# Down projection in split f32r products, with weights loaded into the places of their low parts

### What does this kernel compute?

```python
def reference(x, w_aq, w_ak, w_av, w_ao, w_gate, w_up, w_down):
    xn = _layernorm(x, axis=-1)
    return x + _L0_attn_ref(xn, w_aq, w_ak, w_av, w_ao) + _L0_ffn_ref(xn, w_gate, w_up, w_down)

def _L0_attn_ref(x, w_aq, w_ak, w_av, w_ao):
    q = _rope(jnp.einsum('bim,ghmd->bghid', x, w_aq))
    k = _rope(jnp.einsum('bim,gmd->bgid', x, w_ak))
    v = jnp.einsum('bim,gmd->bgid', x, w_av)
    s = jnp.einsum('bghid,bgjd->bghij', q * D_HEAD ** -0.25, k * D_HEAD ** -0.25)
    p = jax.nn.softmax(s - 1e30 * (i < j), axis=-1)
    o = jnp.einsum('bghij,bgjd->bghid', p, v)
    return jnp.einsum('bghid,ghdm->bim', o, w_ao)

def _L0_ffn_ref(x, w_gate, w_up, w_down):
    h = jax.nn.silu(jnp.einsum('bsh,hi->bsi', x, w_gate)) * jnp.einsum('bsh,hi->bsi', x, w_up)
    h_sparse = _sparsify_2to4(h)          # of each 4 neighbours, the 2 of largest magnitude stay
    return jnp.einsum('bsi,ih->bsh', h_sparse, w_down)
```

### What was edited?

The down projection's weights and activations are split as the other operands are, and `project_down` becomes three f32r matmuls per tile. The new `hidden_high` casts the high part on ScalarE (into the place of `mag`), the new `hidden_low` subtracts the low part on VectorE in place of `hid`, each in two halves per call. Weights are no longer staged: each is loaded into the buffer of its low part and the subtraction is done in place (gate and up, whose order changes in the split, are loaded into the places of `wd_hi` and of `inv_row`). `heads_t` and `ot_lo` share a place. Key, value, query-0, gate and up weights are split in smaller pieces, the pieces are spread anew over VectorE and GpSimd, the 18 + 4 warm-up matmuls become 18 + 2 + 2, the products of the first batch are ordered so that those with low parts come last, and the written orders of all engines are rearranged. `gate_and_up` treats the first batch as `project` does. The core of the diff:

```diff
-    K_W, Q0_W, GATE0_W, UP0_W, V_W, Q1_W, Q2_W, O0_W, UP1_W, Q3_W, GATE1_W, O1_W, O2_W, O3_W = range(14)
-    QUERY_W, HEADS_W = [Q0_W, Q1_W, Q2_W, Q3_W], [O0_W, O1_W, O2_W, O3_W]
-    GATE_W, UP_W = [GATE0_W, GATE1_W], [UP0_W, UP1_W]
-    LOADS = [K_W, O0_W, Q0_W, GATE0_W, UP1_W, UP0_W, Q2_W, Q1_W, V_W, GATE1_W, O2_W, Q3_W, O1_W, O3_W]
-    HI_ON_SCALAR = [K_W, O0_W, Q0_W, GATE0_W, UP1_W, UP0_W, Q1_W, Q2_W, V_W, GATE1_W, O2_W, Q3_W, O1_W, O3_W]
-    LO_ON_VECTOR = [K_W, GATE0_W, V_W]
-    LO_ON_POOL = [O0_W, Q0_W, UP0_W, Q1_W, O2_W, GATE1_W, Q2_W, Q3_W, UP1_W, O1_W, O3_W]
-
-    IN_STAGE, IN_WD_0, IN_WD_1, IN_INV_0, IN_INV_1, IN_MAG, IN_HID, IN_HEADS, IN_P1 = range(9)
-    PLACE_OF = {K_W: IN_P1, Q0_W: IN_HID, GATE0_W: IN_WD_0, UP0_W: IN_WD_1, V_W: IN_STAGE, Q1_W: IN_INV_0,
-                Q2_W: IN_INV_1, O0_W: IN_HEADS, UP1_W: IN_MAG, Q3_W: IN_STAGE, GATE1_W: IN_WD_0, O1_W: IN_STAGE,
-                O2_W: IN_WD_1, O3_W: IN_STAGE}
+    K0_W, K1_W, V0_W, V1_W, Q00_W, Q01_W, Q1_W, Q2_W, Q3_W, O0_W, O1_W, O2_W, O3_W, D0_W, D1_W, GATE0_W, UP0_W, GATE1_W, UP1_W = range(19)
+    GATE00_W, GATE01_W, UP00_W, UP01_W, GATE10_W, GATE11_W, UP10_W, UP11_W = range(19, 27)
+    KEY_W, VALUE_W, HEADS_W, DOWN_W = [K0_W, K1_W], [V0_W, V1_W], [O0_W, O1_W, O2_W, O3_W], [D0_W, D1_W]
+    QUERY_W = [[Q00_W, Q01_W], [Q1_W, Q1_W], [Q2_W, Q2_W], [Q3_W, Q3_W]]
+    GATE_W, UP_W = [[GATE00_W, GATE01_W], [GATE10_W, GATE11_W]], [[UP00_W, UP01_W], [UP10_W, UP11_W]]
+    HI_ON_SCALAR = [K0_W, V0_W, K1_W, GATE00_W, Q00_W, Q01_W, GATE01_W, UP00_W, UP01_W, V1_W, GATE11_W,
+                    GATE10_W, Q1_W, D0_W, UP10_W, O0_W, UP11_W, Q2_W, O1_W, Q3_W, O3_W, D1_W, O2_W]
+    LO_ON_VECTOR = [K0_W, V0_W, Q00_W, Q01_W, O0_W, Q2_W, Q3_W, O3_W, D1_W]
+    LO_ON_POOL = [K1_W, GATE00_W, GATE01_W, UP00_W, UP01_W, Q1_W, GATE11_W, GATE10_W, V1_W, UP10_W, O1_W,
+                    D0_W, UP11_W, O2_W]
+
...
-        wd = sb("wd", [P, A, R, M])
+        wd_hi, wd_lo = sb("wd_hi", [P, A, R, M], F32R), sb("wd_lo", [P, A, R, M], F32R)
+        wk_raw, wv_raw = sb("wk_raw", [P, G, KC, D], over="wk_lo"), sb("wv_raw", [P, KC, G, D], over="wv_lo")
+        wq_raw, wo_raw = sb("wq_raw", [P, G, H, KC, D], over="wq_lo"), sb("wo_raw", [P, G, H, M], over="wo_lo")
+        wd_raw = sb("wd_raw", [P, A, R, M], over="wd_lo")
...
+        ot_hi, ot_lo = sb("ot_hi", [P, TT, H, P], F32R), sb("ot_lo", [P, TT, H, P], F32R, over="heads_t")
         hid = sb("hid", [P, R, T])
         mag = sb("mag", [P, R, T])
+        hid_hi, hid_lo = sb("hid_hi", [P, R, T], F32R, over="mag"), sb("hid_lo", [P, R, T], F32R, over="hid")
+        gate_raw = [sb("gate_raw0", [P, W_FREE], over="wd_hi"), sb("gate_raw1", [P, W_FREE], over="inv_row")]
+        placed["second_half"] = placed["wd_hi"] + 4 * W_FREE
+        up_raw = [sb("up_raw0", [P, W_FREE], over="second_half")]
+        placed["second_half"] = placed["inv_row"] + 4 * W_FREE
+        up_raw.append(sb("up_raw1", [P, W_FREE], over="second_half"))
...
-            def load_down():
-                pieces_gone(sp, IN_WD_0)
-                pieces_gone(sp, IN_WD_1)
-                sp.dma_start(wd[:], w_down.rearrange("(a p r) m -> p a r m", a=A, r=R)).then_inc(wd_loaded, 16)
-
             def first_batch():
+                load_x(0)
+                load(K0_W)
+                load_tables()
+                load(V0_W)
+                load(K1_W)
+                load(GATE0_W)
                 load_identity()
-                load_x(0)
-                load(K_W)
-                load_tables()
+                load(Q00_W)
+                load(Q01_W)
+                load(UP0_W)
+                load_x(2)
+                load(V1_W)
+                load(GATE1_W)
+                load(UP1_W)
+                load(Q1_W)
+                load_x(1)
+                load(D0_W)
+                load_x(3)
                 load(O0_W)
-                load(Q0_W)
-                load(GATE0_W)
-                load(UP1_W)
-                load(UP0_W)
+                load(D1_W)
+                load(O1_W)
                 load(Q2_W)
-                load_x(2)
-                load(Q1_W)
-                load(V_W)
-                load_x(1)
-                load_x(3)
-                load(GATE1_W)
+                load(Q3_W)
+                spread_inverses(0, 0)
+                load(O3_W)
                 load(O2_W)
-                load(Q3_W)
-                load_down()
-                spread_inverses(0, 0)
-                load(O1_W)
                 spread_inverses(0, 1)
-                load(O3_W)
                 spread_inverses(0, 2)
 
...
+                _, raw, hi, lo = pieces[k]
+                piece_high(pool, k)
+                pool.tensor_tensor(lo, raw, hi.bitcast(F32), ALU.subtract).then_inc(pool_split, 1)
...
             def split_hi(k):
-                _, _, raw, hi, _ = pieces[k]
-                piece_loaded(act, k)
+                load, raw, hi, _ = pieces[k]
+                act.wait_ge(weight_loaded[load], 16)
+                if k in DOWN_W:
+                    for half in (GATE_W, UP_W)[DOWN_W.index(k)][0]:
+                        piece_split(act, half)
...
+            def hidden_high(it, a, tiles=range(TT)):
+                n = it * A + a
+                act.wait_ge(kept_ready, n + 1)
+                for t in tiles:
+                    rows = slice(t * P, (t + 1) * P)
+                    act.copy(hid_hi[:, :, rows], hid[:, :, rows]).then_inc(kept_hi_ready, 1)
...
+                _, raw, hi, lo = pieces[k]
+                piece_high(dve, k)
+                dve.tensor_tensor(lo, raw, hi.bitcast(F32), ALU.subtract).then_inc(vec_split, 1)
...
+            def hidden_low(it, a, tiles=range(TT)):
+                n = it * A + a
+                for t in tiles:
+                    dve.wait_ge(kept_hi_ready, n * TT + t + 1)
+                    rows = slice(t * P, (t + 1) * P)
+                    dve.tensor_tensor(hid_lo[:, :, rows], hid[:, :, rows], hid_hi[:, :, rows].bitcast(F32), ALU.subtract
+                                      ).then_inc(down_ready, 1)
...
             def small_tables():
+                dve.wait_ge(ident_loaded, 16)
...
             def first_batch():
                 fill_warm()
                 variances(0)
+                small_tables()
                 inverse_roots(0)
                 normalize(0)
-                split_lo(K_W)
+                split_lo(K0_W)
+                split_lo(V0_W)
                 xt_low(0)
-                small_tables()
+                split_lo(Q00_W)
+                split_lo(Q01_W)
                 rotate_keys(0)
-                split_lo(GATE0_W)
                 rotate_queries(0, 0)
                 variances(1)
-                split_lo(V_W)
                 hidden(0, 0, (0, 1))
                 maxima(0, 0)
                 rotate_queries(0, 1)
                 invert_sums(0, 0)
                 p_low(0, 0, (0,))
+                split_lo(O0_W)
                 values_low(0)
...
             def batch(it):
                 normalize(it)
                 maxima(it - 1, 3)
-                p_low(it - 1, 2, (0,))
+                p_low(it - 1, 2, (0, 1))
                 xt_low(it)
                 compare_members(it - 1, 1)
-                p_low(it - 1, 2, (1, 2))
+                scale_heads(it - 1, 2, (0,))
+                p_low(it - 1, 2, (2,))
                 rotate_keys(it)
-                scale_heads(it - 1, 2, (0,))
-                invert_sums(it - 1, 3)
                 scale_heads(it - 1, 2, (1,))
                 rotate_queries(it, 0)
-                p_low(it - 1, 3)
+                p_low(it - 1, 3, (0,))
+                invert_sums(it - 1, 3)
+                p_low(it - 1, 3, (1, 2))
                 maxima(it, 0, (0,))
                 keep_two_of_four(it - 1, 1)
                 maxima(it, 0, (1,))
+                hidden_low(it - 1, 1)
+                scale_heads(it - 1, 3, (0,))
                 rotate_queries(it, 1)
                 hidden(it, 0, (0,))
...
-            def project(it, use, hi, lo):
+            def project(it, use, hi, lo, pieces_of):
 
                 for i in range(2):
                     bank_free(it, use + i)
+                    if isinstance(it, int):
+                        heads = [(c, h) for h in range(2) for c in range(KC)]
+                        piece_high(pe, pieces_of[i])
+                        for c, h in heads:
+                            pe.matmul(pj[i][:, h * T:(h + 1) * T], hi(c, 2 * i + h), xt_hi[:, c],
+                                      start=(c, h) == (0, 0), stop=False, skip_group_check=True)
+                        wait_count(pe, xt_ready, it, KC, KC)
+                        for c, h in heads:
+                            pe.matmul(pj[i][:, h * T:(h + 1) * T], hi(c, 2 * i + h), xt_lo[:, c],
+                                      start=False, stop=False, skip_group_check=True)
+                        piece_split(pe, pieces_of[i])
+                        for c, h in heads:
```

(126 more changed lines are left out.)

323 lines of the change are left out of this document (158 added, 165 removed).

### What did one profiled run look like?

One profiled execution on the slowest core, in us unless ns is written; L12 is line 12 of the kernel. 1 busy time (PEld: TensorE's weight loads), 2 busy tenths in 40 slices (PEclk: granted clock), 3 DMA queues, 4 the chain that ended last, 5 costly groups with the idle time before them and its releaser, 6 DMA issues.

```text
span 305.2 us, 6126 instructions
## 1 busy us (share of the span) xinstructions
PE 292.0 (96%) x2109; PEld 270.5 (89%) x2109; DVE 246.9 (81%) x459; ACT 206.3 (68%) x484; POOL 147.5 (48%) x115
## 2 busy tenths in 40 slices
PE   8579899999999999999999999999999999999896
PEld 2468788999998999999999999999999999999794
DVE  3899897959979587978979677987988767997945
ACT  3789968869446877568465886668464886848441
POOL 1697998393591536035391615234292534335030
PEclk9979999999999999999999999999999999999999
DMA  7993452023030010122030020132030001120231
GB/s 218 346 311 102 168 141 81 1 71 70 5 71 2 1 55 18 39 69 62 9 71 0 0 51 20 34 71 52 19 71 0 0 25 46 34 71 26 48 71 35
DMA packets 23247, 19.72 MB, mean 65 GB/s; under 512 B 3008, under 2 KB 21952, under 8 KB 23232
## 3 DMA queue, kind: packets, MB, share of 16 engines
q1 hardware_dynamic: 23232, 19.53, 24.1%
HBM read 18.22 MB, written 1.31 MB: 64 GB/s over the span
## 4 chain that ended last, share of the span: by engine, by line
PE 78%; DVE 13%; DMA 6%; issue 2%; ACT 1%; POOL 0%; SPq 0%; DVEq 0%
PE banks L1005 20%; PE banks L1007 19%; PE banks L1006 19%; PE banks L1170 8%; PE banks L1121 6%; PE banks L1084 4%; DMA inv_row<-inverse_rows 3%; DMA inverse_rows<-row_inv_t 2%; DVE rot L737 1%; DVE rot L738 1%; DVE qt L739 1%; DMA x_sb<-in_L_attn_x_dram 1%; DVE p L694 1%; DVE wv_lo L680 1%; DVE neg_max L757 1%
## 5 line engine op out<-in xcount | busy, mean ns | idle before, releaser
L374 POOL TENSOR_TENSOR qt<-qt,rot 128x512 f32<-128x512 f32 x32 | 41.0, 1287 | 57.6 <-DVE qt L739 57.6
L391 POOL TENSOR_TENSOR ot_lo<-heads_t,ot_hi 128x512 fp32r<-128x512 f32 x30 | 38.6, 1288 | 40.6 <-ACT ot_hi L512 40.6
L772 DVE TENSOR_TENSOR pt_lo<-banks,pt_hi 128x512 fp32r<-128x512 f32 x48 | 32.2, 681 | 17.6 <-ACT pt_hi L505 17.6
L482 ACT ACTIVATE p<-banks,neg_max 128x256 f32<-128x256 f32 x64 | 29.7, 490 | 18.6 <-DVE neg_max L757 18.6
L1005 PE MATMUL banks<-xt_hi,wq_hi 128*128 128x256 f32 x128 | 37.1, 290 | 3.1 <-POOL wq_lo L363 2.4
L1005 PE MATMUL banks<-wo_hi,ot_hi 128*128 128x256 f32 x128 | 37.6, 294 | 0.3 <-DVE ot_lo L806 0.3
L505 ACT CAST pt_hi<-banks 128x512 fp32r<-128x512 f32 x48 | 28.3, 597 | 12.1 <-PE banks L1121 11.8
L1007 PE MATMUL banks<-xt_hi,wq_lo 128*128 128x256 f32 x128 | 36.3, 283 | 0.0
L1006 PE MATMUL banks<-xt_lo,wq_hi 128*128 128x256 f32 x128 | 36.3, 283 | 0.0
L1007 PE MATMUL banks<-wo_hi,ot_lo 128*128 128x256 f32 x128 | 35.9, 281 | 0.0
L1006 PE MATMUL banks<-wo_lo,ot_hi 128*128 128x256 f32 x128 | 35.9, 281 | 0.0
(11 more groups left out here) (132 smaller groups left out, 934.9 us busy)
## 6 DMA issues: line engine op xcount, KB each, us to landing
inv_row<-inverse_rows SPq DMA_DIRECT2D x16, 512.0 KB, 5.0
x_sb<-in_L_attn_x_dram SPq DMA_DIRECT2D x4, 256.0 KB, 5.9
wd<-in_L_ffn_w_gate_dram SPq DMA_DIRECT2D x2, 512.0 KB, 6.0
inv_row<-in_L_attn_w_aq_dram SPq DMA_DIRECT2D x2, 512.0 KB, 8.4
wd<-in_L_ffn_w_down_dram SPq DMA_DIRECT2D x1, 1024.0 KB, 5.0
stage<-in_L_attn_w_ao_dram SPq DMA_DIRECT2D x2, 512.0 KB, 5.2
out_dram<-x_sb SPq DMA_DIRECT2D x3, 256.0 KB, 2.2
p<-in_L_attn_w_ak_dram SPq DMA_DIRECT2D x1, 512.0 KB, 4.3
```

What stands on the lines that cost most here:

```text
L374: pool.tensor_tensor(target, target, rot[:, i], ALU.add).then_inc(rope_done, 1)
L391: pool.tensor_tensor(ot_lo[:, t], heads_t[:, t], ot_hi[:, t].bitcast(F32), ALU.subtract).then_inc(o_ready, 1)
L482: e = act.activation(p1[:, h], s1[:, h // 2, h % 2 * T:(h % 2 + 1) * T], ACT.Exp, bias=neg_max[:, 1, h:h + 1], accum_out=row_sum[:, g % 2, ...
L772: dve.tensor_tensor(pt_lo[:, j], tp[(5 * g + j) % 2].rearrange("p (h q) -> p h q", h=H), pt_hi[:, j].bitcast(F32), ALU.subtract).then_inc( ...
```

### How fast was the old version?

| | before |
|---|---|
| median of 3 runs, us | 307.49 (306.55 to 308.67) |
| the profiled execution, its own time, us | 306.97 |
| its span in the trace, us | 305.2 |
| PE (TensorE matmul) busy | 292.0 us, 96% |
| PEld (TensorE weight load) busy | 270.5 us, 89% |
| DVE (VectorE) busy | 246.9 us, 81% |
| ACT (ScalarE) busy | 206.3 us, 68% |
| POOL (GpSimd) busy | 147.5 us, 48% |
| chain that ended last, by engine | PE 78%, DVE 13%, DMA 6%, issue 2%, ACT 1% |
| PE busy tenths, 40 slices of 7.63 us | 8579899999999999999999999999999999999896 |

### What was expected?

TensorE was taken to bound the kernel past the start: 307.5 - 4.4 (cheaper products) + 2 (new waits) - 3 (start) = 302.1 us. It predicted 302 us, range 296.5 to 307.

### What happened to the run time?

The kernel now needs 2.9% more time.

The changed kernel takes 316.08 us (315.40 to 316.41, 4 runs), beside 307.95 us for the kernel before on the same chip: a ratio of 1.029 (1.026 to 1.032). It is slower. The profiled execution has a span of 314.1 us, against 305.2.

What follows compares the result with a forecast made beforehand.

Steps and rivals of the forecast that it cites:

- TensorE bounds the loop turn: Past the start, from 160 to 230 us, TensorE is busy 69.98 of 70.00 us, so its time saved is time saved.
- The split products save 0.63 us per call: Down projection: 24 split products take 2.99 us instead of 3.62 for 8 f32 matmuls; seven saturated calls save about 4.4 us.
- Of 4.4 us saved, 2 go to new waits: Whole kernel: added casts and subtractions fit tightly in the in-order program; 2 us of new TensorE waits charged, an estimate.
- VectorE reaches about 60.4 us of work in a turn: Loop turn: with 2.7 us of added subtractions VectorE reaches 60.4 of 68.7 us, which fits.
- The start gives 3 us: Start: VectorE loses two gate subtractions and loads stop waiting for places, against later identity and more splits; 3 us off net.
- The tail stays the same within a microsecond: Kernel's end: the tail, a chain through the last softmax, stays the same within a microsecond.
- The strongest slower case: Seven calls: cast and subtraction, 1.30 us, unhidden before each, 9.1 us of waits; start gains nothing; 312 us.

### Why was the prediction wrong?

The main cause of the slower kernel is the late identity, with VectorE's small tables waiting for it ahead of the normalization. The kernel before with nothing but the identity load moved to ninth place and VectorE's small tables moved ahead of the inverse roots took 315.53 us, 8.4 us over its own time and as much as the whole change costs. In the changed kernel VectorE stands 6.75 us for that load, and TensorE's first transposes start at 14.9 us and not at 7.9: 7.0 of the 8.9 us by which the profiled execution grew, 1.3 of them from one small VectorE step that lasted as long as a GpSimd instruction beside it. Taking the late identity out again gives back less than that, as said below, so it is not the only cause.

The prediction said 302 us, from 307.5 - 4.4 for cheaper products + 2 for new waits - 3 for the start. Point by point:

- *TensorE bounds the loop turn.* Right for the kernel before: it was busy 69.98 of 70.00 us.
- *The split products save 0.63 us per call.* A little high: TensorE's busy time in two turns, with four calls, fell from 140.01 to 137.88 us, 0.53 us per call, and with the plain down projection put back alone a turn was 1.0 to 1.1 us longer. Seven calls are then worth 3.7 us and not 4.4. The 0.63 us set modelled ends of the last products against each other.
- *Of 4.4 us saved, 2 go to new waits.* Wrong size: all of it went, and more. A turn took 70.6 and 70.1 us, against 70.0. TensorE waits 1.3 to 1.4 us per turn for the low part of transposed probabilities, 4.7 us in five places of the whole kernel, where the kernel before has 0.9 us in one, since the new order puts the transposes ahead of the queries while VectorE still rotates the queries before. With that order undone alone the turn was 71 us: 0.9 us for the low part of the kept activations and 0.5 us for queries took its place, and why the turn grew beyond that stays open. With VectorE's activation subtractions left out, the turn stayed at 69.9 to 70.3 us and the wait of 1.3 us was the same. So the saving is real and is given back in waits that go with the order, not through VectorE's added subtractions.
- *VectorE reaches about 60.4 us of work in a turn.* Right: 60.5 and 59.9.
- *The start gives 3 us.* This is the step that failed. The prediction named the identity load, and the wait of VectorE for it, and gave it no price: it set it off in one figure against subtractions that left VectorE. Measured, the start and first batch together went from 71.6 to 78.9 us, 7.3 us longer, 10.3 us off the forecast; the turns and the rest miss by about 4 more. The other side of that figure was wrong too: VectorE's work in the first batch did not shrink, it grew from 54.80 to 59.95 us. The price could be estimated before: the identity stood first of all loads, and eight loads with 1,856 KB are issued ahead of it in the new order. At the 241 GB/s that the kernel before moved in its first 10 us, these and the identity itself take about 8 us, and the transposes, which need the identity, started at 7.9 us; only after it does VectorE now normalize.
- *The tail stays the same within a microsecond.* It and the loop's last turn took 94.5 us, against 93.5. Where that microsecond arises was not tested.
- *The strongest slower case, 312 us, from unhidden casts and subtractions before each down projection.* The kernel was slower, but not so: TensorE waits nowhere for those in the loop of the changed kernel. That 312 us lies nearer to the measured time than 302 is chance.

One thing keeps the cause from being a plain sum. With the identity first alone, the changed kernel took 314.68 us, and with ScalarE's cast of the transposed input also moved ahead of two splits that wait for weights, 312.70 us. So 1.4 and then 3.4 of 8.1 us came back, not 7. Behind the identity stood the wait for the gate weights (4.3 us, seen once the identity was early), and behind both VectorE, which in the second of these kernels has 1.7 us of waits between 12.84 and 75 us. What the remaining 5 us over the kernel before are made of is read from that kernel's profile: first transposes at 9.4 us, +1.5; first batch 65.5 us, +1.8; two turns +0.9; the rest +0.8. The first of these is the small tables, which still stand ahead of the inverse roots and wait 1.98 us there for the causal table. In the first batch VectorE is busy 60.74 us against 54.80; about 3.0 us of that are three small steps of the inverse roots, on a 128x6 tile, which take 1.18 to 1.20 us each and not 0.17.

That VectorE sets the first batch is supported but not shown. The batch took 61.5 us and not 64.0 when VectorE's activation subtractions were left out, but 2.0 us of that are two of the small steps, which were short again. It took 75.0 us and not 65.5 when VectorE's instructions grew beside GpSimd. With the plain down projection put back VectorE's busy time there did not fall at all (59.91 and 59.95 us), as other instructions grew. A clean relief was not made.

### What carries over to other kernels?

Before a load is moved back, find everything that waits for it, and what stands behind that wait on an engine that runs its steps in the written order: here a 64 KB table, which the first transposes and a small copy need, held the normalization and so TensorE. When the work on the limiting engine gets cheaper, ask whether the order that makes room for the new helper steps opens a wait elsewhere; here 1.1 us per turn was saved and 1.3 us waited. And undoing a wait gives back only what the next one leaves: look for the wait behind it before pricing the first.

### What did the runs show of the hardware?

VectorE and GpSimd shut each other out. With three weight subtractions moved from VectorE to GpSimd, a VectorE comparison with both operands in SBUF, begun while GpSimd was inside a 128x1024 subtraction, grew from 0.95 to 3.13 us, and GpSimd's next subtraction of that size from 2.37 to 3.13 us; rotations that read PSUM kept 0.69 us beside GpSimd's sums. It shows in the changed kernel too: the last Newton step of the inverse roots on a 128x2 tile took 1.49 us (12.46 to 13.95) beside this subtraction of GpSimd (12.42 to 13.93):

```profile
12.42 1.51 POOL L368 TENSOR_TENSOR wg_lo<-gate_raw,wg_hi 128x512 fp32r<-128x512 f32 x1 [2.65 <-ACT wg_hi L461]
```

In the kernel before with the late identity, GpSimd was idle there, and the same step took 0.16 us:

```profile
12.55 0.16 DVE L713 TENSOR_TENSOR rstd<-rstd,newton 128x2 f32<-128x2 f32 x1
```

That is 1.3 us of the 7.0 us by which the changed start is longer; the other 5.7 are as many as the late identity cost in the kernel before.

The Trainium skill's page "SBUF — State Buffer", section "SBUF: two separate sides", states that VectorE and GpSimd share a port pair under an exclusive lock, held for a whole instruction, and that a VectorE instruction with two SBUF inputs takes part when GpSimd reads SBUF. The trace agrees: 1.49 us against 0.16 for the same tiny step, ending with GpSimd's instruction.

The late start also cost clock. In the changed kernel, after 7.35 us without work of TensorE, the granted clock from 10 to 20 us was 0.62, where the kernel before has 0.83, and four products took 0.85 us in the first keys (19.40 to 20.25 us), against 0.47 us for four such products in later queries (33.10 to 33.57). In the kernel before with the late identity, the first batch grew by 2.4 us beside the 5.7 us of later start: TensorE's busy time in it rose by 3.2 us, from 56.54 to 59.73, with the same work at a granted clock of 0.91 and not 0.97.
